# Receivers' rows of the third attention phase: spread from the home rows and loaded, in place of gathered

### What does this kernel compute?

```python
dst = jnp.minimum((50000 * uniform(25000) ** 2.0).astype(jnp.int32), 49999)
_o = jnp.argsort(dst, stable=True); src = src[_o]; dst = dst[_o]
...
def _gat(x, src, dst, W, a_src, a_dst, b, concat):     # third call: 256 -> 6 heads x 128, mean over heads
    h = (x @ W).reshape(n, h_, c_)
    e = (h * a_src).sum(-1)[src] + (h * a_dst).sum(-1)[dst]
    e = jnp.where(e > 0, e, 0.2 * e)
    w = jnp.exp(e - segment_max(e, dst)[dst])
    alpha = w / (segment_sum(w, dst)[dst] + 1e-16)
    out = segment_sum(h[src] * alpha[:, :, None], dst)
    return out.mean(axis=1) + b
h = elu(_gat(h, src, dst, W3, as3, ad3, b3, False) + h @ s3W + s3b)
```

### Which lines change?

In the third phase alone, the receivers' rows `got[:, :, 1]` are no longer gathered by GpSimd. At the head of the phase two gathers and two scatters put the rows of runs that cross partitions into the home places of those partitions. Then, beside the 196 score gathers, the home rows are loaded unit by unit from the last to the first, ScalarE multiplies each by a mask that is one at a run's last slot, VectorE carries the rows backwards along the runs, and SyncE stores the result to `filled`. In the main loop SyncE loads `filled` unit by unit. Two index columns are prepared in the `homes` phase.

```diff
+        K["filled"] = dram("filled", (U, P, 2 * HC))
...
+                v.tensor_copy(K["lead_from"][:, :], one[:, 3:4])
+                step(v.tensor_reduce(flag[:, 0:1], K["leadend"][:, :], AX.X, ALU.add))
+                step(v.scalar_tensor_tensor(flag[:, 1:2], one[:, 0:1], float(TB), one[:, 5:6], ALU.mult, ALU.add))
+                step(v.scalar_tensor_tensor(flag[:, 1:2], flag[:, 1:2], float(NPAD - 1 - SKIP), flag[:, 0:1], ALU.add, ALU.mult))
+                v.tensor_scalar(K["lead_to"][:, :], flag[:, 1:2], float(SKIP), None, ALU.add)
...
+            fillin, fillout, run_end = sb("fillin", [P, RG, 2, HC]), sb("fillout", [P, RG, 2, HC]), sb("run_end", [P, T])
...                                                            # SyncE
-                    turns(sp, U, RG, [(load, 0), (store_acc, 3)], tail=[(U + 1, lambda: load(XI, XK))])
+                    def load_home(i, k):
+                        j = RG * i + k
+                        if i:
+                            sp.wait_ge(s_fill, j - RG + 1)
+                        sp.dma_start(flat(fillin[:, k]), homes_in[U - 1 - j]).then_inc(s_fillld[k], 16)
+
+                    def store_filled(i, k):
+                        j = RG * i + k
+                        sp.wait_ge(s_fill, j + 1)
+                        sp.dma_start(K["filled"][U - 1 - j], flat(fillout[:, k])).then_inc(s_fillst[k], 16)
+
+                    def load_dst(i, k):
+                        sp.wait_ge(s_diff, upto(i, k, 2))
+                        sp.dma_start(flat(got[:, k % 2, 1]), K["filled"][RG * i + k]).then_inc(s_dst[k % 2], 16)
+
+                    sp.wait_ge(s_fixst, 32)
+                    turns(sp, U, RG, [(load_home, 0), (store_filled, 2)])
+                    for k in range(RG):
+                        sp.wait_ge(s_fillst[k], 16 * units(k))
+                    turns(sp, U, RG, [(load_dst, 0), (load, 1), (store_acc, 4)], tail=[(U + 2, lambda: load(XI, XK))])
...                                                            # GpSimd
+                if n == 2:
+                    gather(pool, fix[:, 0, :], table, K["hidx"][:, T - 1:T]).then_inc(s_fix, 16)
+                    gather(pool, fix[:, 1, :], table, K["lead_from"][:, :]).then_inc(s_fix, 16)
+                    pool.wait_ge(s_fix, 32)
+                    pool.indirect_dma_start(table, bass.IndirectOffsetOnAxis(K["homeI"][:, T - 1:T], 0), fix[:, 0, :], None,
+                                            bounds_check=NR - 1, oob_is_err=False).then_inc(s_fixst, 16)
+                    pool.indirect_dma_start(table, bass.IndirectOffsetOnAxis(K["lead_to"][:, :], 0), fix[:, 1, :], None,
+                                            bounds_check=NR - 1, oob_is_err=False).then_inc(s_fixst, 16)
                 for t in range(T):
                     gather(pool, seen[:, t, :], K["sd"][n], K["srcb"][:, t:t + 1]).then_inc(s_seen, 16)
...
-                    for side, index in enumerate((K["srcb"], K["hidx"])):
+                    for side, index in enumerate((K["srcb"], K["hidx"]) if n < 2 else (K["srcb"],)):
...                                                            # VectorE
-                    v.wait_ge(s_got[k % 2], 128 * i + (64 * (k // 2) + 64))
+                    u_before = 2 * i + k // 2
+                    if n < 2:
+                        v.wait_ge(s_got[k % 2], 64 * u_before + 64)
+                    else:
+                        v.wait_ge(s_got[k % 2], 32 * u_before + 32)
+                        v.wait_ge(s_dst[k % 2], 16 * u_before + 16)
...
+                    def fill_back(i, k):
+
+                        j = RG * i + k
+                        at = 2 * (U - 1 - j)
+                        v.wait_ge(s_ended, j + 1)
+                        if i:
+                            v.wait_ge(s_fillst[k], 16 * i)
+                        step(v.scalar_tensor_tensor(fillout[:, k, 1, :], fillout[:, (k - 1) % RG, 0, :], K["cnext"][:, at + 1:at + 2],
+                                                    fillin[:, k, 1, :], ALU.mult, ALU.add))
+                        step(v.scalar_tensor_tensor(fillout[:, k, 0, :], fillout[:, k, 1, :], K["cnext"][:, at:at + 1],
+                                                    fillin[:, k, 0, :], ALU.mult, ALU.add))
+                        v.sem_inc(s_fill, 1)
...
+                    turns(v, U, RG, [(fill_back, 0)])
                 v.wait_ge(s_seen, 16 * T)
...                                                            # ScalarE
+                if n == 2:
+                    def end_rows(i, k):
+                        j = RG * i + k
+                        at = 2 * (U - 1 - j)
+                        act.wait_ge(s_fillld[k], 16 * i + 16)
+                        for t in range(2):
+                            last = act.activation(fillin[:, k, t, :], fillin[:, k, t, :], ACT.Copy, scale=run_end[:, at + t:at + t + 1])
+                        last.then_inc(s_ended, 1)
+
+                    act.wait_ge(s_end, 1)
+                    turns(act, U, RG, [(end_rows, 0)])
```

More of the change, by code:

```diff
@@ L129, in build @@
             K[m] = sb(m, [P, T], I32)
-        for m in ("last_sidx", "last_lidx", "lead_idx", "exI"):
+        for m in ("last_sidx", "last_lidx", "lead_idx", "exI", "lead_from", "lead_to"):
             K[m] = sb(m, [P, 1], I32)
@@ L1005, in homes @@
         one = sb("one", [P, 8])
+        flag = sb("flag", [P, 2])
         ends = sb("ends", [P, 2])
@@ L2049, in gat @@
             s_put = [K["dma_sem"](f"g{n}_put{k}") for k in range(RG)]
+            fix = sb("fix", [P, 2, HC])
+            fillin, fillout, run_end = sb("fillin", [P, RG, 2, HC]), sb("fillout", [P, RG, 2, HC]), sb("run_end", [P, T])
+            s_fix, s_fixst = K["dma_sem"]("g2_fix"), K["dma_sem"]("g2_fixst")
+            s_fillld, s_fillst = ([sem(f"{c}{k}") for k in range(RG)] for c in ("fillld", "fillst"))
+            s_dst = [sem(f"dst{k}") for k in range(2)]
+            s_end, s_ended, s_fill = sem("end"), sem("ended"), sem("fill")
         table = K["rows"][n]
@@ L2091, in _ @@
                 else:
-                    turns(sp, U, RG, [(load, 0), (store_acc, 3)], tail=[(U + 1, lambda: load(XI, XK))])
+                    homes_in = homes_of(table)
+                    def load_home(i, k):
[15 more added lines that the diff above has]
+                    turns(sp, U, RG, [(load_dst, 0), (load, 1), (store_acc, 4)], tail=[(U + 2, lambda: load(XI, XK))])
             @block.gpsimd
@@ L2217, in _ @@
                     weave(v, A.vector(v, step, 0, FIRST, 0, ALONE), step)
+                else:
+                    def fill_back(i, k):
[9 more added lines that the diff above has]
+                        v.sem_inc(s_fill, 1)
+                    step(v.tensor_scalar(run_end[:, :], K["cnext"][:, :], -1.0, 1.0, ALU.mult, ALU.add))
+                    step(v.memset(run_end[:, T - 1:T], 1.0))
+                    v.sem_inc(s_end, 1)
+                    step(v.memset(fillout[:, RG - 1, 0, :], 0.0))
+                    turns(v, U, RG, [(fill_back, 0)])
                 v.wait_ge(s_seen, 16 * T)
```

### Where does the old version spend its time?

How to read it: one execution, slowest core, us unless ns; L and a number is a source line. 1 busy time by engine, 2 the same in 40 slices (tenths; PEclk the granted TensorE clock), 3 DMA queues, 4 the chain that set the end, 5 groups by cost and what they waited for, 6 DMA issues and landing times. The chain is left out here.

```text
span 6242.5 us, 88335 instructions
## 1 busy us (share of the span) xinstructions
PE 4197.0 (67%) x20840; PEld 3078.8 (49%) x20840; DVE 3998.3 (64%) x13563; ACT 3486.6 (56%) x8858; POOL 3942.8 (63%) x4450
## 2 busy tenths in 40 slices
PE   1333339997436666799979699976488860188885
PEld 0111125554225555577768588856477750044443
DVE  4444446666758898666644577754588860387776
ACT  0111114445868888788856355546466650088887
POOL 2777767773666676355547466657266657577776
PEclk8555559998557777899989899987699985599998
DMA  5222226544966777699979699976499970144443
GB/s 212 63 63 63 63 64 129 129 132 140 290 203 206 224 221 224 225 330 335 341 267 328 214 357 357 359 236 195 143 322 335 337 240 5 25 135 131 132 131 97
DMA packets 796519, 1248.42 MB, mean 200 GB/s; under 512 B 257432, under 2 KB 401572, under 8 KB 794344
## 3 DMA queue, kind: packets, MB, share of 16 engines
q1 hardware_dynamic: 669832, 1027.99, 49.6%
q0 software_dynamic: 126176, 214.79, 13.2%
HBM read 581.00 MB, written 669.13 MB: 200 GB/s over the span
## 5 line engine op out<-in xcount | busy, mean ns | idle before, releaser
L442 POOL DMA_INDIRECT g_got<-rows,srcb x588 | 579.3, 985 | 520.4 <-DVE g_diff L2135 375.6
L442 POOL DMA_INDIRECT g_seen<-sd,srcb x588 | 567.3, 965 | 250.2 <-issue 192.9
L442 POOL DMA_INDIRECT g_got<-rows,hidx x588 | 601.6, 1023 | 179.2 <-issue 179.2
L2306 PE MATMUL g_pY<-g3w,g_dT 128*128 128x512 f32 (+1 forms) x1568 | 559.2, 512 | 2.6 <-ACT g_heads L2365 2.3
L442 POOL DMA_INDIRECT l_got<-x,edge_idx x393 | 373.3, 950 | 205.1 <-DVE l_bu L1368 99.8
L442 POOL DMA_INDIRECT e_xs<-in_x,e_slot x392 | 386.1, 985 | 119.5 <-issue 119.5
L610 PE MATMUL e_psT<-ident,e_acc 128*128 128x128 f32 x196 | 93.2, 475 | 524.1 <-DVE e_acc L563 524.1
L637 ACT ACTIVATE e_attv<-e_logit,batt 128x1 f32<-128x1 f32 x196 | 57.7, 295 | 674.7 <-DVE e_logit L550 674.7
L2306 PEld LDWEIGHTS g_pY<-g3w,g_dT 128*128 128x128 f32 x1568 | 307.2, 201 | 229.2 <-issue 211.9
L1520 PE MATMUL g_bank<-g2d,g_hx 128*128 128x264 f32 x1568 | 406.0, 388 | 0.0
L2365 ACT ACTIVATE g_heads<-g_pY,g_s 128x128 f32<-128x128 f32 x1176 | 321.0, 391 | 109.4 <-PE g_pY L2306 109.2
(11 more groups left out here) (516 smaller groups left out, 14504.0 us busy)
## 6 DMA issues: line engine op xcount, KB each, us to landing
g_pre<-home_pre SPq DMA_DIRECT2D x198, 264.0 KB
rows<-g_h SPq DMA_DIRECT2D x198, 256.0 KB
rows<-l_hh SPq DMA_DIRECT2D x98, 512.0 KB
turned<-l_hhT SPq DMA_DIRECT2D x98, 512.0 KB
g_hx<-turned SPq DMA_DIRECT2D x98, 512.0 KB
rows<-g_hh SPq DMA_DIRECT2D x98, 512.0 KB
turned<-g_hhT SPq DMA_DIRECT2D x98, 512.0 KB, 5.1
accd<-g_acc SPq DMA_DIRECT2D x196, 256.0 KB
```

The lines of the kernel that those rows point to most:

```text
L442: return pool.indirect_dma_start(dst, None, table, bass.IndirectOffsetOnAxis(idx, 0))
L2306: last = pe.matmul(to, dT[:, k % 2, kb, t * P:(t + 1) * P], rhs, start=(kb == 0), stop=(kb == KB - 1))
```

### How long did it take before?

| | before |
|---|---|
| time, median of 3 runs | 6248.74 us (6246.23 to 6250.42) |
| profiled execution, its own time | 6244.32 us |
| its span, granted TensorE clock | 6242.5 us, 0.813 |
| 5160 to 5300 us (score gathers): PE, DVE, ACT busy | 0.00, 0.00, 0.00 us |
| the same: POOL busy, DMA share, granted clock | 103.65 us, 0.08, 0.50 |
| 5400 to 5450 us (softmax): DVE busy | 40.98 of 50 us |
| 5500 to 6150 us (main loop): DMA | 132 GB/s |
| the same: `pre` load of 140 KB, issue to landing | 3.1 us (median) |
| whole span, page: `turned<-g_hhT`, 512 KB | 5.1 us |

### What was predicted before the run?

GpSimd's issue of six indirect transfers per unit was taken to bound the third phase's main loop. From 6248.7 us, minus 72 for the loop and plus 13 for the score stage, came 6190 us, range 6160 to 6232.

### Did it help?

New time over old: 0.9907, so faster.

| | before | changed |
|---|---|---|
| time, median | 6249.58 us (6246.23 to 6251.77, 4 runs) | 6188.75 us (6183.18 to 6205.83, 4 runs) |
| profiled execution, its own time | 6244.32 us | 6193.82 us |
| its span | 6242.5 us | 6191.9 us |

The ratio of the times is 0.9907, with a 95% interval of 0.9894 to 0.992.

The account below looks back on a forecast made before the run.

Parts of the forecast that it names:

- the main cause: Third phase's main loop: GpSimd's six indirect transfers, 7.8 us per unit, set the pace; two fewer leave 5.2 us.
- the size of the loop's gain: Third phase's main loop: from 7.74 to 7.0 us per unit, over 98 units, gives back 72 us.
- the reason given for the disturbed gathers: Score stage: the 51 MB moved disturbs gathers, as one took 4.67 us during the 1,188 KB load; 5 us added.
- The 0.74: Main loop: gain in us per unit, with 7.74 us before and 7.0 expected from a range of 6.9 to 7.1.
- The 98: Main loop: the number of units, each expected to gain 0.74 us, 72 us in all.
- its idle 0.9 us in every second unit: Main loop: ScalarE must idle about 0.9 us every second unit behind a half product, so 6.9 to 7.1 us, not 6.4.
- The expected fall of TensorE's clock: Main loop: TensorE's granted clock falls a little from 0.93.
- The price in the score stage: Score stage: 13 us more, about 8 for two gathers, their landing and two scatters first, 5 for disturbed gathers.
- The spreading is hidden: Score stage: 98 spreading steps at about 2 us, 200 us, run hidden beside 196 gathers taking 245 us on GpSimd.
- The way to a slower kernel: Score stage: 9 us loads and stores make steps 3.6 us, the stage 353 us, time about 6285 us; slower 0.05.
- the sum: Whole kernel: 6248.7 us less 72 from the loop plus 13 in the score stage gives 6190 us.

### Why was the prediction right, point by point?

The change took the gathers of the receivers' rows away from GpSimd in the third phase, spread those rows beforehand beside the score gathers, and had SyncE load them. I forecast 6190 us (6160 to 6232); the kernel took 6188.75 us, a ratio of 0.9907 (0.9894 to 0.992). The time and the main cause were right; the size of the loop's gain and the reason given for the disturbed gathers were not.

**The main cause: GpSimd's issue time had set the loop's pace.** The forecast said that six indirect transfers of 1.3 us per unit, 7.8 us, were the pace, and that with two of them gone GpSimd leaves the path. The loop went from 7.58 to 6.73 us per unit on average, 81.7 us less, more than the whole gain. That it is the issue, and not the data, was shown by adding two gathers of 48-byte rows per unit for which nothing waits: the loop went back to 7.54 us and the time to 1.0026 (1.0014 to 1.0037) of the kernel before. With one such gather the loop stayed at 6.73. On the Trainium skill's page "DMA: Bandwidth & Descriptors" ("SWDGE vs HWDGE vs iDMA") transfers issued from GpSimd have their descriptors written by a program on its cores, while SyncE's are made by hardware. By that the trace agrees: a gather takes GpSimd 950 ns with rows of 48 bytes and 978 with rows of 1,024, and SyncE's issue of a 256 KB load takes 0.4 us.

**The gain of the loop: right in kind, both of its factors off.** The forecast multiplied 0.74 us by 98 units and had 72 us; measured were 81.7 us. The 0.74 was too little. It came from a step of 7.0 us behind the change, where the measured one is 6.8 in place of 7.8. The forecast had itself named ScalarE's 6.3 us of work and its idle 0.9 us in every second unit, which make 6.75; both were measured (6.3 us, and 0.45 us of waiting a unit), and what it put on top of them did not come. The 98 was too much. The first 14 steps took 88 us in both kernels, because in the kernel before GpSimd issues four transfers and no scatters for the first eleven units; only the other 83 gained, 1.0 us each. The two errors partly cancel, so that the 72 us lie nearer to the 81.7 than the reasoning deserved. The expected fall of TensorE's clock did not come either: it rose from 0.93 to 1.00, and TensorE's work per unit went from 6.3 to 5.9 us. ScalarE is what binds: with its two table loads of 1.28 us in every second unit taken away (its logarithm replaced by a copy) the loop fell to 6.26 us and the time to 0.9836 of before, whereas the same edit in the kernel before gave 0.9994 (0.9984 to 1.0004). VectorE, 95% busy then, is the likely next; no run tested it.

**The price in the score stage: the sum right, the reason of one term wrong.** The forecast was 13 us, 8 for the two gathers, their landing and the two scatters, and 5 for gathers disturbed by the 51 MB moved. The stage grew from 255.0 to 269.1 us, and fell to 254.9 with the spreading left out. Of the 14.1 us, 11.4 pass before the first score gather, 2.7 of them because the first scatter took 3.74 us in place of 1.0; without these the head cost 8.7. The 196 gathers took 257.0 us to the use of the last, against 254.4 before, where one of them alone took 4.67, 3.7 more than the others. So the other gathers lost 6 us. But the forecast took the slow gather for the work of the score table's 1,188 KB load and carried that over to the 51 MB. The traces show otherwise. That load had landed when the slow gather began, and four gathers beside it took 0.95 us. The slow transfer runs beside a VectorE instruction of 4.25 us and ends about 0.8 us after it, in both kernels. Of 150 gathers beside the spreading the 31 that met no VectorE instruction took at most 0.947 us, though the DMA share was 0.82. The delays come with VectorE's two operations per spreading step. No run took these operations away and left the loads and stores, so this rests on how the instructions lie in the traces.

**The spreading is hidden: right.** Forecast were 2 us a step and 200 us; it took 2.09 and 203.1 us, and its last store started 42 us before the scores were complete. The way to a slower kernel, steps of 3.6 us under the gathers' traffic, did not occur at a DMA share of 0.82.

**What the sum left out.** The first loads of the spread rows start only when the softmax is done; that stretch grew by 1.9 us. The stretch from the last difference to the end took 65.6 us instead of 60.2, in both traces of the changed kernel and with the spreading left out (65.4), but 60.2 and 61.2 with one or two small gathers put back. It lies behind the last scatter: from the end of its issue to the end of the span are 14.0 us in the changed kernel, 7.4 before and 8.5 with one small gather put back. What causes that stays open. So the terms are 10 us more from the loop, against 1 us more in the score stage and 7 us left out, and the sum comes within 2 us of the measured gain of 60.8 us. That is luck: the agreement is closer than that of its terms. Everything ahead of the phase took 9.7 us more in the profiled execution, but this moves by more than that without the change. In the kernel before with the logarithm replaced, whose program is the same up to there, the score table's load came at 5154.9 us, against 5126.6 in the first trace of before, and in three variants of the changed kernel run beside it at 5147.8 to 5157.7.

### What carries over to other kernels?

Count the indirect transfers that GpSimd issues per step, at what one costs in the trace (here 1.3 us with its issue gap, whether a row has 48 or 1,024 bytes), and compare it with the busy time per step of the next engine and its waits: only the part above that is to be gained, here one of the two removed gathers' issues would have been enough. Count the steps too: those at the head of a pipelined loop can have fewer transfers, and gain nothing. Where the indices are sorted, so that gathered rows are runs of one home row, a copy carried along the run by otherwise idle engines and a plain load by SyncE replace a gather, and cost little if a stage with free engines and a free DMA is there to hide it. Then look for the new binder: a cost that was worth nothing clear of noise before (two table loads every second unit, 0.06%) was worth 0.7 to 0.9% behind the change. The Trainium skill's page "ScalarE: Activation LUTs" ("Table sets: the hidden batching unit") lists a set that holds both exp and ln, with which the loads between them would fall away. In these kernels the logarithm and the exponential behind it each had a load of 1.28 us; no run here tried the common set.

### What did the runs show of the hardware that was not expected?

TensorE's granted clock was higher in the faster loops. Between 5600 and 5900 us it was 0.93 in the kernel before and 0.94 with two small gathers put back, both with TensorE busy 81% of the time, and 0.95 in the kernel before without its table loads, at 80%. It was 1.00 in the changed kernel, with the table loads and without them, at 87% and 92%. A mean of 0.93 is part of the stretch at the lower of the clock's two levels, 1.2 GHz, the rest at 2.4. In the kernel before TensorE's longest wait for the difference there was 2.9 us, in the changed kernel 1.4. The mean of a matmul record of the product fell from 513 to 488 ns (5500 to 6100 us). So in these traces the loops that kept TensorE busier had the higher clock, not the lower one.

The page "TensorE: Matmul & The Clock Gate" of the Trainium skill (Part 1) describes the clock as gated down by idleness and released by activity, not lowered by work. By that rule the rise is what one would expect, and the traces here agree in its direction.

A DMA share of 0.82 with 254 GB/s in all, nearly all of it SyncE's, left GpSimd's gathers undisturbed, and VectorE's instructions did not. In the changed kernel's score stage, from 5165 to 5363 us, the 31 gathers that met no VectorE instruction took 0.947 us at most. The 36 that took over 0.97 us, up to 1.20, each began while a VectorE instruction of 0.48 us ran and ended 0.81 to 0.82 us after its end. The longest cases are a gather of 4.67 us before the change and a scatter of 3.74 us behind it, each beside the same VectorE instruction of 4.25 us, with the DMA at 1 GB/s in the first. So a GpSimd transfer in a trace that takes longer than its fellows is to be laid beside VectorE's instructions before it is put down to traffic.
